# Retention's batches 0 to 5 in one loop, row scatters behind the loop's first turn, the table of experts behind the last masks

## The diff under test

Three things. The retention's batches 0 to 5 run in one loop of three turns on TensorE and on VectorE, as they already did on ScalarE; the semaphores `r_ps` and `r_free` start at 2, so that the waits of the loop need no case for the first batches. `selected()` (the 16 transposes of the gates), and ScalarE's copy of its result, stand ahead of the loop instead of behind batch 1's scores. GpSimd starts its row scatters when batches 0 and 1 have been retained (`r_ps` at 4), which ends the loop's first turn. The table of experts for the slots (`tile_experts`, `tile_experts2`) is made behind the last masks instead of behind the masks of batch 0.

```diff
             def decay(b, par, j):
 
                 dve.wait_ge(S["s_ready"], b * 4 + (j + 1))
-                if later(b, 2):
-                    dve.wait_ge(S["r_ps"], b - 1)
+                dve.wait_ge(S["r_ps"], b + 1)
...
             slots_known()
-            for b in range(2):
-                for j in range(4):
-                    decay(b, b, j)
-                    if b == 0 and j < 2:
-                        states(j)
-                query_decay(b + 1, 1 - b)
-                if b == 0:
-                    tile_experts()
-                    tile_experts2()
-            with dve.Fori(0, NB // 2 - 2) as i:
+            for j in range(2):
+                states(j)
+            with dve.Fori(0, NB // 2 - 1) as i:
                 for par in range(2):
                     for j in range(4):
-                        decay(i * 2 + (2 + par), par, j)
-                    query_decay(i * 2 + (3 + par), 1 - par)
+                        decay(i * 2 + par, par, j)
+                    query_decay(i * 2 + (1 + par), 1 - par)
             for par in range(2):
                 for j in range(4):
                     decay(NB - 2 + par, par, j)
                 if par == 0:
                     query_decay(NB - 1, 1)
             dve.sem_inc(S["dve_done"], 1)
+            tile_experts()
+            tile_experts2()
...
             scores(0, 0)
             project(1)
             hidden_bias()
-            scores(1, 1)
-            retain(0, 0)
-            project(2)
             selected()
-            with pe.Fori(0, NB // 2 - 2) as i:
+            with pe.Fori(0, NB // 2 - 1) as i:
                 for par in range(2):
-                    b = i * 2 + (2 + par)
-                    scores(b, par)
-                    project(i * 2 + (3 + par))
-                    retain(i * 2 + (1 + par), 1 - par)
-            scores(NB - 2, 0)
-            project(NB - 1)
-            retain(NB - 3, 1)
+                    scores(i * 2 + (1 + par), 1 - par)
+                    project(i * 2 + (2 + par))
+                    retain(i * 2 + par, par)
             scores(NB - 1, 1)
             retain(NB - 2, 0)
             centred(0)
...
             act.wait_ge(S["turned_ps"], 1)
...
+            act.wait_ge(S["turned_ps"], 2)
+            nc.scalar.activation(gT, bank[5][:, :], ACT.Copy).then_inc(S["turned_sb"], 1)
             act.wait_ge(S["st_ps"], 2)
             act.wait_ge(S["st_sb"], 2)
             values_out(0, 0)
             values_out(1, 1)
-            act.wait_ge(S["turned_ps"], 2)
-            nc.scalar.activation(gT, bank[5][:, :], ACT.Copy).then_inc(S["turned_sb"], 1)
             with act.Fori(0, NB // 2 - 1) as i:
...
-            for name, n in (... ("dn_evac", 1), ("dn_ready", 2),
+            for name, n in (... ("dn_evac", 1), ("dn_ready", 2), ("r_ps", 2), ("r_free", 2),
...
             pool.wait_ge(S["dve_done"], 10)
             pool.wait_ge(S["scattered"], 16)
+            pool.wait_ge(S["r_ps"], 4)
             for w in range(2):
```

More of the change, by code:

```diff
@@ L1227, in retain @@
                 pe.wait_ge(S["vs_sb"], b + 1)
-                if later(b, 2):
-                    pe.wait_ge(S["r_free"], b - 1)
+                pe.wait_ge(S["r_free"], b + 1)
                 o = bank[6 + par]
@@ L1267, in centred @@
             def centred(q):
-                pe.wait_ge(S["r_free"], 2 * q + 2)
+                pe.wait_ge(S["r_free"], 2 * q + 4)
                 if q == 0:
@@ L1289, in spread @@
                 if q == 1:
-                    pe.wait_ge(S["r_free"], NB)
+                    pe.wait_ge(S["r_free"], NB + 2)
                 for r in range(4):
@@ L1622, in values_out @@
                 if later(b, 2):
-                    act.wait_ge(S["r_ps"], b - 1)
+                    act.wait_ge(S["r_ps"], b + 1)
                 act.sem_inc(S["act_past"], 1)
@@ L1629, in ret_out @@
             def ret_out(b, par):
-                act.wait_ge(S["r_ps"], b + 1)
+                act.wait_ge(S["r_ps"], b + 3)
                 act.sem_inc(S["act_past"], 1)
@@ L1661, in square @@
                 act.wait_ge(S["gc_ready"], q + 1)
-                act.wait_ge(S["r_ps"], NB - 1)
+                act.wait_ge(S["r_ps"], NB + 1)
                 nc.scalar.activation(hbuf[:, 1, q, :], bank[C_BANK[q]][:, :], ACT.Square).then_inc(S["gsq_ready"], 1)
@@ L1712, in _ @@
             link = Chain(pool, S["pool_link"])
-            for name, n in (("psd_free", 4), ("ab_free", 8), ("p_ready", 2), ("y_free", 1), ("p_free", 8), ("dn_evac", 1), ("dn_ready", 2),
+            for name, n in (("psd_free", 4), ("ab_free", 8), ("p_ready", 2), ("y_free", 1), ("p_free", 8), ("dn_evac", 1), ("dn_ready", 2), ("r_ps", 2), ("r_free", 2),
                             ):
```

## What the kernel has to compute

```python
    # second layer: x = x + retention(xn) + experts(xn)
    xh = x.reshape(B, S, HEADS, HEAD)
    q = jnp.einsum('bshd,hde->bshe', xh, Wq)      # k, v alike
    scores = jnp.einsum('bnhd,bmhd->bhnm', q, k) * D[None]
    ret = jnp.einsum('bhnm,bmhd->bnhd', scores, v)
    ret = (ret - mu) * jax.lax.rsqrt(var + EPS)
    ret = ret.reshape(B, S, HIDDEN) * gn_w + gn_b
    gated = x @ W1
    out = gated * jax.nn.sigmoid(gated) + ret
    return out @ W2
...
    probs = jax.nn.softmax(logits, axis=-1)
    topv, topi = jax.lax.top_k(probs, NUM_SELECTED)
    gate = jnp.sum(jax.nn.one_hot(topi, NUM_BANKS) * topv[..., None], axis=-2)
    h = jax.nn.relu(jnp.einsum('bsd,edh->bseh', tensor, W1) + b1)
    y = jnp.einsum('bseh,ehm->bsem', h, W2) + b2
    out = jnp.einsum('bse,bsem->bsm', gate, y)
```

## Where the time went without the edit

| | before |
|---|---|
| median of 3 runs | 734.21 us (733.27 to 738.62) |
| profiled execution, its own time | 733.04 us |
| span of the profile | 731.2 us |
| TensorE busy | 561.5 us (77%) |
| VectorE busy | 511.0 us (70%) |
| GpSimd busy | 439.9 us (60%) |
| ScalarE busy | 331.3 us (45%) |
| chain that ended last, another core or an unknown queue | 6% |
| chain that ended last, issue | 9% |

### One profiled run, no edit

The page is one execution under the profiler, slowest core; times in us unless marked ns, Lnnn a source line. Parts: engine busy times, 40 slices in busy tenths (PEclk is TensorE's granted clock), DMA queues, the critical chain, the costliest instruction groups (busy, mean ns, idle before and its releaser), DMA issues.

```text
span 731.2 us, 12962 instructions
## 1 busy us (share of the span) xinstructions
PE 561.5 (77%) x3447; PEld 412.4 (56%) x3448; DVE 511.0 (70%) x1212; ACT 331.3 (45%) x802; POOL 439.9 (60%) x541
## 2 busy tenths in 40 slices
PE   3598947998999899897958887407651788999991
PEld 3433425766766677675725565405410667999990
DVE  7666599999999999999966242456710447666664
ACT  2733595746666565574304252117400544444440
POOL 3200178999999999999786767741376000555551
PEclk9999987999999999999869999857755798999996
DMA  7998000000000000003014253679011010222115
GB/s 229 187 308 249 5 0 1 1 1 1 1 1 0 0 0 0 0 0 115 1 27 133 74 167 105 209 247 345 19 47 51 2 31 4 62 58 56 53 33 172
DMA packets 55016, 54.81 MB, mean 75 GB/s; under 512 B 7743, under 2 KB 44182, under 8 KB 53952
## 3 DMA queue, kind: packets, MB, share of 16 engines
q1 hardware_dynamic: 49584, 42.57, 19.5%
q0 software_dynamic: 5392, 11.76, 6.0%
HBM read 34.24 MB, written 21.12 MB: 76 GB/s over the span
## 4 chain that ended last, share of the span: by engine, by line
PE 39%; DVE 21%; POOL 13%; issue 9%; ACT 7%; another core or an unknown queue 6%; DMA 3%; DVEq 1%; SPq 0%; ACTq 0%; POOLq 0%
DVE arena L508 7%; PE bank L1368 6%; PE bank L1355 5%; PE bank L1054 5%; POOL expert_rows L1833 4%; POOL bd L1780 4%; PE bank L1056 4%; PE bank L1024 4%; PE bank L959 2%; DVE arena L471 2%; PE bank L994 2%; POOL arena L1792 2%; DMA xnw<-expert_rows 1%; DVE bn L310 1%
## 5 line engine op out<-in xcount | busy, mean ns | idle before, releaser
L508 DVE TENSOR_TENSOR_SCAN arena<-bank,arena 128x256 f32<-128x256 f32 x256 | 160.8, 667 | 5.3 <-issue 5.3
L1876 POOL DMA_INDIRECT pair_rows<-w1b,xnT x48 | 50.4, 1050 | 101.0 <-DVE w1b L769 75.1
L1518 ACT ACTIVATE arena<-delta,nega 128x256 f32<-128x256 f32 (+1 forms) x256 | 107.6, 499 | 7.6 <-DVE delta L460 5.7
L1792 POOL TENSOR_TENSOR arena<-arena 128x256 f32<-128x256 f32 x128 | 98.2, 771 | 19.2 <-DVE arena L471 14.1
L1054 PE MATMUL bank<-bd,xnw 128*128 128x258 f32 x256 | 84.8, 414 | 14.5 <-DVE arena L508 12.1
L1024 PE MATMUL bank<-arena,ident 128*128 128x256 f32 x256 | 79.2, 393 | 8.7 <-POOL arena L1792 6.1
L471 DVE SCALAR_TENSOR_TENSOR arena<-arena,inva,bank 128x256 f32<-128x256 f32 x192 | 82.5, 456 | 0.0
L1771 POOL TENSOR_TENSOR bd<-cfs,btok 128x258 f32<-128x258 f32 x128 | 79.3, 640 | 0.0
L1056 PE MATMUL bank<-bd,xnw 128*128 128x256 f32 x256 | 78.0, 387 | 0.0
L1054 PEld LDWEIGHTS bank<-bd,xnw 128*128 128x128 f32 x256 | 44.2, 193 | 38.4 <-DVE arena L508 19.8
L1501 ACT ACTIVATE hbuf<-bank,inva 128x256 f32<-128x256 f32 x64 | 26.8, 469 | 74.6 <-PE bank L1042 74.5
(11 more groups left out here) (284 smaller groups left out, 1123.5 us busy)
## 6 DMA issues: line engine op xcount, KB each, us to landing
expert_rows<-bd SPq DMA_DIRECT2D x8, 1024.0 KB, 10.0
xnT<-expert_rows SPq DMA_DIRECT2D x4, 1024.0 KB
bd<-in_w SPq DMA_DIRECT2D x4, 1024.0 KB, 13.2
arena<-in_w SPq DMA_DIRECT2D x4, 1024.0 KB, 13.9
slots_in<-bd POOLq DMA_DIRECT2D x1, 3120.0 KB
xnT<-slots_in SPq DMA_DIRECT2D x48, 65.0 KB
xnw<-expert_rows SPq DMA_DIRECT2D x3, 1024.0 KB
bd<-in_w SPq DMA_DIRECT2D x8, 256.0 KB, 4.1
```

The costliest lines, as they stand in the source:

```text
L508: m = V.tensor_tensor_scan(zb[:, s % 8, r, :], dw_bank(par, s)[:, r * L:(r + 1) * L], abar[:, s % 8, r, :], 0.0, ALU.add, ALU.mult)
L1518: m = nc.scalar.activation(abar[:, s % 8, r, :], delta[:, h, bass.ds(b * L, L)], ACT.Exp, scale=negs[:, h, n:n + 1])
L1792: nc.gpsimd.tensor_tensor(zb[:, s % 8, 0, :], zb[:, s % 8, 0, :], zb[:, s % 8, 1, :], ALU.add).then_inc(S["q_ready"], 1)
L1876: nc.gpsimd.indirect_dma_start(out=yd, out_offset=bass.IndirectOffsetOnAxis(ap=xs[:, u, P:P + 1].bitcast(I32), axis=0), in_=ys[:, u % 4, : ...
```

## Measured

New time over old: 1.0041, so close to no change.

The changed kernel takes 736.92 us against 733.98 us (medians of 42 runs each): ratio 1.0041, 95% interval 1.0025 to 1.0057. The forecast was 724 us, so the change is 2.9 us slower where 10 us less were expected, and within 1%.

The account below looks back on a forecast made before the run. Engines beside the 32 scatters were taken to wait for unfetched instructions, held up by descriptors. Batch 7's scores at 580 instead of 590.8 gain 10.8 us, a slower clock costs about 1: 734.2 - 10 = 724 us, range 705 to 739.

Parts of the forecast that it names:

- the idle time beside the 32 scatters: While GpSimd issues the scatters, 522.23 to 564.7 us, other engines barely move; work resumes at 568.07, at batch 2's scores.
- the engines wait for instructions not yet fetched: Beside the 32 scatters, fetching seems held up by the scatters' descriptors; work resumes 3.4 us behind the last scatter.
- the 42.17 us: ScalarE's idle time ahead of one copy beside the scatters, read as waiting for instructions not yet fetched.
- TensorE's 4 matmuls in the 15 us behind 551: Beside the scatters: 78 matmuls in 23.4 us, then 4 in 15, against 400 in 18 us afterwards; read as waiting for fetches.
- should then run from what is already fetched: Retention loop's turns two and three, its body brought in before the scatters begin, run at 3.8 us a batch.
- hide four batches behind the scatters: Loop turns two and three pass beside the scatters; batch 7's scores likeliest at 580 instead of 590.8, gaining 10.8 us.
- The price of the later start: First turn of two batches ends near 534 us instead of 522; last scatter issued near 576.5, work resumes near 580.
- strongest way to be slower: Scatters precede some engine's full first turn, or each turn refetches: four batches left at 580, some 8 us back, 742 us.
- the move of the table of experts: The table's 2 us, made behind the last masks, fall where VectorE waits anyway.

## Afterwards

### Why the prediction was wrong

**What bounds the stage was read rightly in one half.** The prediction took the idle time beside the 32 scatters for something that the scatters do to the other engines. The runs show this. With the scatters put behind the last batch the same loop ran with TensorE busy 18.89 of 20.5 us. With GpSimd waiting after every fourth scatter the waits of 20 us fell to 3 to 5 us, and the time fell to 713.83 us (0.978 of the kernel before) although the scatters took 8 us longer.

**The other half, that the engines wait for instructions not yet fetched, does not stand.** In the changed kernel no packet landed on the instruction queues from 538.7 to 597.2 us, while TensorE got through 67 matmuls, one to five at a time, and VectorE and ScalarE were released twice. Should the trace lack some packets, a missing one of 16 KB, as one comes for some 200 to 300 instructions, would still not explain a wait after every one to five matmuls. With the later start alone, in the old code, two packets of instructions landed within 4.2 us of the first scatter's start, and VectorE's next wait was 19.81 us long all the same. By what way the scatters hold up engines whose instructions are there remains open. No run changed the scatters themselves (their size, their number of rows, the engine that issues them). Part of the 42.17 us that the prediction read off was no such wait either. ScalarE's copy reads the 16 transposes of `selected()`, and TensorE, held up itself, ended them only at 552.70 us:

```profile
552.33 0.37 PE L1264 MATMUL bank<-ident,sc 128*16 128x128 f32 x1 [0.84 <-issue]
```

So 26.8 us of the 42.17 were a wait for TensorE, and TensorE's 4 matmuls in the 15 us behind 551 were few because it then waited for ScalarE.

**The step that failed: turns two and three of the loop "should then run from what is already fetched", and so "hide four batches behind the scatters".** The prediction let the first turn bring the loop's body in for all three turns. The body was there: 869 of TensorE's instructions passed without a packet on its queue. But it didn't help. In the second turn TensorE stood still from 2.6 us behind the first scatter on, at matmuls that the first turn had executed. Of the four batches whose scores stand in these two turns (3 to 6), 3 and 4 were done when the engines came free, and batches 5, 6 and 7 were left where the forecast had 7 alone. Two runs say the same. With the loops written out, the time was the same within what the runs resolve (ratio 1.0075 against 1.0041, intervals overlapping) and so were ScalarE's waits (16.6 and 19.4 us against 18.8 and 20.4). With the later start alone, TensorE stopped at the same matmul of a body that it executed for the first time. The Trainium skill's page "Runtime: NRT & Kernel Launch", section "Instruction fetch mechanics", says that a taken branch whose target isn't among the last two blocks makes an engine fetch anew before it goes on. In this trace the branches of the loop made TensorE fetch nothing, so this is not what stopped it.

**The price of the later start was sized rightly.** Forecast were a first scatter 12 us later, the last issued 12 us later and work resumed at 580 us. Counted from the same event the first was 13.3 us later, the last 13.0 us, and the engines came free 13.1 us later.

**The main cause of the measured outcome** is the balance of the two: the stall moved 13.1 us back and three batches, 11.6 us of them, were done ahead of its end, so the stage ended 2.3 to 2.5 us later, against 2.9 us in the medians. That these agree so well is partly luck: the kernel before has medians of 733.98, 732.94 and 729.46 us in the three sets of runs, and with the scatters back at their old place the trace shows the first expert 2.3 us ahead of the kernel before, where the runs have a ratio of 1.0035. The length of the stall didn't change: the scatters took 41.2 us from first to last issue instead of 41.5. The prediction named this outcome as its strongest way to be slower, put down to causes that the traces don't show (an engine without its whole first turn, or each turn fetching its body anew), with four batches left and 742 us. By its own numbers, 12 us later less two batches of 3.8 us, that case would have been some 4 us slower and not 8; one batch more got done than it allowed for. To "within 1%", where the time came out, it gave 0.09. That 736.92 us lies inside its range of 705 to 739 us is no merit of its account, which had 10 us less. Nothing in the trace of before showed a loop's second turn running beside dense scatters, and the forecast took it for granted.

**The parts.** The loop and the new order alone, with the scatters at their old place, gave 1.0035 (1.0000 to 1.0069); the later start alone, in the old code, 1.0097 (1.0060 to 1.0135); both 1.0041. As times they don't add up. Counted in the traces to the first expert, one execution each, they nearly do: 2.3 us earlier, 4.4 us later, and both together 2.5 us later. One part of this is seen in the traces. In the old code the transposes of `selected()` and ScalarE's copy of them hold up the scores of batch 2 and push the tied scatters 2.2 us further back (+22.8 against +20.7 us); the new order takes that away. The prediction put the move of the table of experts at nothing, and that was right: at its old place it ran beside batch 1's scores. The differences of the times to these sums aren't settled.

### What to carry to other kernels

Many indirect DMAs issued back to back can hold up all other engines; idle time with "issue" or an unnamed releaser between instructions that share no semaphore is the sign. It is not yet the cause: look at the packets of the instruction queues in that window before you call it fetching, and at the order of the code for a wait that the profile doesn't name. Moving the work about under such a stall only changes what is left at its end; wait for the DMAs in small groups (here 1.3 us for each drain against waits of 20 us), or put the block where the others have nothing to do. A loop is no shelter: here the turns that needed no fetch were held up like code that ran for the first time.

### What the hardware showed that was not expected

The hold-up has a size that goes with the run of scatters: with groups of four VectorE's waits were 2.7 to 4.7 us (a group takes 6.4 us with its pause), against 19.8 and 21.0 us with groups of 16. The engines are not hit alike. TensorE got 30 matmuls in the 21.3 us from 565.30 on, about one every 0.7 us, while VectorE executed one instruction and ScalarE three, all right behind the release. In the changed kernel both were released 2.9 us behind the pause and 4.5 us behind the start of the last scatter.

Fetches of instructions were quick beside the scatters, 0.55 to 1.27 us for a packet. The Trainium skill's page "DMA: Bandwidth & Descriptors", section "Queues, rings and completion order", says that each DMA engine takes turns between its queues packet by packet. By that a fetch should not wait for all of the descriptors queued ahead, and these packets agree. In the expert stage of the same kernel, with one scatter every 2 us, TensorE was busy 69.56 of 70 us.

```profile
630.00:700.00 70.00, 69.56 (x576) 66.83 (x575) 45.09 (x169) 30.75 (x102) 35.44 (x35) 1.00 0.21 57
```

That line is the window from 630 to 700 us in the kernel before, GpSimd issuing 35 scatters in it.
